# Moving parts of the shared expert's products and second matmuls into the routed experts' loop, and the order of the final additions

### What is the reference?

```python
logits = flat @ gate_w
scores = softmax(logits) + gate_b
_, topi = top_k(scores, K)                       # K = 2 of 16 experts
def per_expert(gid, w1, w3, w2):
    ...
    vals, idx = top_k(wm, capacity)              # capacity 320
    y = _swiglu(flat[idx], w1, w3, w2) * where(valid, vals, 0)[:, None]
...
out = zeros.at[idxs].add(ys)
shared = vmap(lambda w1, w3, w2: _swiglu(flat, w1, w3, w2))(sw1, sw3, sw2)   # S = 2, H = 256
out = out + shared.mean(0)
x = x + _layernorm(out)
```

### Which lines change?

Three of the twelve late products (numbers 4 to 6) are done by VectorE in the third expert. Half of the first group's second matmuls (parts 0 and 1, eight matmuls) are done by TensorE in the last expert but one, between the transposes for the last expert and that expert's own second matmuls; with fewer than three experts both are done behind the loop. GpSimd and SyncE read the number of experts on a semaphore of its own, ahead of the list of experts, and the two copies of the list come later on VectorE, for which the third of the first prefix matmuls goes to bank 6. At the end the last group's addition of choices comes ahead of the second group's statistics.

```diff
--- before.py
+++ after.py
@@ -42,7 +42,7 @@
 AHEAD = 4
 LISTS_AHEAD = 4
 UNROLLED = 8
-IN_SECOND = 4
+IN_EXPERT = {1: (0, 4), 2: (4, 7)}
 SCALED = (1, 2)
 BY_SCALAR = 2
 START = 4
@@ -236,7 +236,7 @@
 
 
         P_BANK, BASE_BANK = (4, 4, 7), 7
-        FIRST_BANK = (4, 2, 7)
+        FIRST_BANK = (4, 2, 6)
         G_BANK, U_BANK = (1, 2), (3, 5)
         UP_BANK = [3, 5, 6, 7, 0, 1, 2, 4] + [(3, 5, 0, 1)[u % 4] for u in range(HALF_UPS - 8 - LATE_UPS)] + [6] * LATE_UPS
 
@@ -315,6 +315,7 @@
         s_y1 = sem("expert_first_tile_copied")
         s_yl = [sem(f"y{g}_loaded") for g in range(B)]
         s_y3 = sem("choices_added")
+        s_n = sem("number_of_experts_ready")
         s_warm = sem("zero_rows_gathered")
         s_sum = sem("result_summed")
         s_n4, s_fin, s_out = sem("result_normed"), sem("result_ready"), sem("out_written")
@@ -439,8 +440,9 @@
                 at = slice(4 * q, 4 * q + 4)
                 sp.dma_start(by_partition(htab, 0, at), h[:, at, :]).then_inc(s_hw, 16)
 
+            sp.wait_ge(s_n, 1)
+            n = in_use(sp)
             sp.wait_ge(s_list, 1)
-            n = in_use(sp)
 
             def load_weights(j, k):
                 e = sp.value_load(elist_i[0:1, bass.ds(j, 1)], min_val=0, max_val=E - 1)
@@ -517,7 +519,7 @@
                 in_offset=bass.IndirectOffsetOnAxis(ap=zeros[:, 0:1].bitcast(i32), axis=0),
                 bounds_check=pool.to_reg(2 * N - 1), oob_is_err=False).then_inc(s_warm, 16)
             pool.wait_ge(s_warm, 16)
-            pool.wait_ge(s_list, 1)
+            pool.wait_ge(s_n, 1)
             n = in_use(pool)
 
             last_token, last_result = pool.to_reg(N), pool.to_reg(2 * N - 1)
@@ -991,7 +993,7 @@
             link(v.tensor_scalar(unflip[:], sign_i[:], -2147483648, None, ALU.bitwise_or))
 
             v.tensor_copy(R[:, CW:CW + 1], cst[:, C_CBASE:C_CBASE + 1])
-            v.tensor_copy(elist_i[:, E:E + 1], rank[:, E - 1:E])
+            v.tensor_copy(elist_i[:, E:E + 1], rank[:, E - 1:E]).then_inc(s_n, 1)
 
             find(5)
             link(v.scalar_tensor_tensor(at_place[:], rank[:], cst[:, C_PLACE:C_PLACE + 1], used[:], ALU.is_equal,
@@ -1015,10 +1017,7 @@
             v.scalar_tensor_tensor(R[:, 0:CW], aboves[:], offs[:, 0:1], tied[:], ALU.add, ALU.add).then_inc(s_R, 1)
             dv.wait_ge(s_spread, 1)
             v.tensor_scalar(e320[:, 0:E], bank[7][:, 272:272 + E], float(CAP), None, ALU.mult)
-            v.tensor_copy(elist_i[:, 0:E], bank[7][:, 272:272 + E]).then_inc(s_list, 1)
-            v.tensor_copy(elist[:], bank[7][:, 272:272 + E])
             link(v.tensor_tensor(gstart[:], off[:], cst[:, C_GBASE:C_GBASE + 1], ALU.add))
-            dv.wait_ge(s_list, 1)
 
             def compare(j, k):
 
@@ -1076,6 +1075,8 @@
             first_position(1)
             dv.wait_ge(s_G, 1 + START)
             first_position(2)
+            v.tensor_copy(elist_i[:, 0:E], bank[7][:, 272:272 + E]).then_inc(s_list, 1)
+            v.tensor_copy(elist[:], bank[7][:, 272:272 + E])
             first_index(1), first_index(2).then_inc(s_tok, 1)
             with dv.If(n > 2):
                 compare(2, 0)
@@ -1120,8 +1121,8 @@
                 for hb in range(HB):
                     dv.wait_ge(s_es, 2 * j + hb + 1)
                     v.tensor_tensor(gue[:, hb], sile[:, hb], bank[U_BANK[hb]][:, 0:CAP], ALU.mult).then_inc(s_eg, 1)
-                if j == 1:
-                    for at in range(IN_SECOND):
+                if j in IN_EXPERT:
+                    for at in range(*IN_EXPERT[j]):
                         product(at)
                 if j + LISTS_AHEAD < E:
                     with only(dv, n, j + LISTS_AHEAD):
@@ -1129,7 +1130,10 @@
 
             places(dv, n, expert)
 
-            for at in range(IN_SECOND, 4 * SU):
+            with dv.If(n < 3):
+                for at in range(*IN_EXPERT[2]):
+                    product(at)
+            for at in range(IN_EXPERT[2][1], 4 * SU):
                 product(at)
 
             def end_stats(b):
@@ -1147,7 +1151,7 @@
                 dv.wait_ge(s_yl[b], 32)
                 v.tensor_tensor(y[:, q, :], y[:, q, :], y[:, NT + q.start:NT + q.stop, :], ALU.add).then_inc(s_y3, 1)
 
-            add_choices(0), add_choices(1), end_stats(0), add_choices(2), end_stats(1), add_choices(3)
+            add_choices(0), add_choices(1), end_stats(0), add_choices(2), add_choices(3), end_stats(1)
             end_stats(2), end_stats(3), residual(0), residual(1), residual(2)
             dv.wait_ge(s_r[3], 2 * B - 1)
             for t in group_tiles(B - 1)[:2]:
@@ -1416,21 +1420,29 @@
             transpose_gathered(0, 0)
             ups(HALF_UPS - LATE_UPS, HALF_UPS)
 
+            pe.wait_ge(s_w2m, 1)
+
+            def down_part(c, k):
+                pe.wait_ge(s_gu, SU * c + k + 1)
+                for t in range(4 * c, 4 * c + 4):
+                    down(t, k)
+
             def expert(j, k):
                 expert_up(j, k)
                 with pe.If(j + LISTS_AHEAD < n):
                     prefixes(j + LISTS_AHEAD, k + LISTS_AHEAD)
                 with pe.If(j + 1 < n):
                     transpose_gathered(j + 1, (k + 1) % AHEAD)
+                    with pe.If(n < j + 3):
+                        with pe.If(n > 2) if k == 0 else nullcontext():
+                            pe.wait_ge(s_tok, j + 2 + START)
+                            down_part(0, 0), down_part(0, 1)
                 expert_down(j, k)
 
             repeated(pe, n, expert)
             pe.wait_ge(s_eg, 2 * n + START)
-            pe.wait_ge(s_w2m, 1)
-            def down_part(c, k):
-                pe.wait_ge(s_gu, SU * c + k + 1)
-                for t in range(4 * c, 4 * c + 4):
-                    down(t, k)
+            with pe.If(n < 3):
+                down_part(0, 0), down_part(0, 1)
 
             def downs(c):
                 for k in range(SU):
@@ -1442,7 +1454,8 @@
                     last = t_.matmul(sum_of(t), ident, y[:, t, :], start=False, stop=t in (3, 7, 11, 13, 15))
                 last.then_inc(s_sum, 1)
 
-            downs(0), downs(1), downs(2)
+            down_part(0, 2), down_part(0, 3)
+            downs(1), downs(2)
             down_part(3, 0)
             sums(0)
             down_part(3, 1), down_part(3, 2)
```

### What does the profiler show before the change?

How to read it: one execution, slowest core, us unless ns; L and a number is a source line. 1 busy time by engine, 2 the same in 40 slices (tenths; PEclk the granted TensorE clock), 3 DMA queues, 4 the chain that set the end, 5 groups by cost and what they waited for, 6 DMA issues and landing times. The chain is left out here.

```text
span 127.8 us, 2801 instructions
## 1 busy us (share of the span) xinstructions
PE 113.8 (89%) x851; PEld 87.2 (68%) x855; DVE 97.7 (77%) x476; ACT 61.8 (48%) x170; POOL 59.0 (46%) x82
## 2 busy tenths in 40 slices
PE   6999999999999998999899799999999699999400
PEld 2338876777797875777785466877776499999300
DVE  4797598896699999989899867779453399068982
ACT  2187358567359952445432523455444200772661
POOL 2283044655998320000000678787787882005770
PEclk9999999999999999999999999999999999999965
DMA  3991000000069380000000687264211200991036
GB/s 111 304 364 36 0 0 0 5 0 3 0 226 358 138 291 12 0 5 0 8 0 0 190 222 211 47 161 61 64 50 47 68 11 8 289 328 40 0 120 208
DMA packets 9894, 12.73 MB, mean 100 GB/s; under 512 B 1548, under 2 KB 7310, under 8 KB 9874
## 3 DMA queue, kind: packets, MB, share of 16 engines
q1 hardware_dynamic: 6962, 7.02, 17.5%
q0 software_dynamic: 1504, 3.71, 10.1%
q10 hardware_dynamic: 1408, 1.77, 3.9%
HBM read 7.60 MB, written 5.05 MB: 99 GB/s over the span
## 5 line engine op out<-in xcount | busy, mean ns | idle before, releaser
L472 POOL TENSOR_TENSOR rstd<-var,half 128x4 f32<-128x4 f32 x16 | 17.3, 1080 | 27.9 <-DVE var L755 18.9
L526 POOL DMA_INDIRECT xg<-htab,tok x13 | 13.5, 1036 | 29.1 <-DVE tok L1070 25.2
L656 ACT ACTIVATE gu<-bank 128x256 f32<-128x256 f32 x32 | 13.8, 442 | 18.8 <-PE bank L1252 18.7
L1247 PE MATMUL bank<-hT,w1s 128*128 128x256 f32 x64 | 20.2, 396 | 0.0
L1252 PE MATMUL bank<-hT,w3s 128*128 128x256 f32 x64 | 19.7, 390 | 0.0
L1174 PE MATMUL bank<-idle 128*128 128x512 bf16 x62 | 17.6, 429 | 1.4 <-DVE idle L761 1.3
L1288 PE MATMUL bank<-w2m,gu 128*128 128x128 f32 x128 | 15.1, 276 | 1.4 <-issue 1.4
L551 POOL DMA_INDIRECT ytab<-ye,dst x13 | 14.2, 1095 | 4.0 <-issue 3.0
L1288 PEld LDWEIGHTS bank<-w2m,gu 128*128 128x128 f32 x128 | 14.6, 192 | 1.8 <-issue 1.8
L657 ACT ACTIVATE upc<-bank 128x256 f32<-128x256 f32 x32 | 13.7, 444 | 0.0
L1174 PEld LDWEIGHTS bank<-idle 128*128 128x128 bf16 x66 | 6.9, 107 | 9.2 <-issue 4.8
(11 more groups left out here) (178 smaller groups left out, 216.9 us busy)
## 6 DMA issues: line engine op xcount, KB each, us to landing
ytab<-zeros POOLq DMA_DIRECT2D x8, 256.0 KB, 3.9
htab<-h SPq DMA_DIRECT2D x4, 264.0 KB, 2.6
y<-ytab SPq DMA_DIRECT2D x4, 256.0 KB, 5.3
y<-ytab ACTq DMA_DIRECT2D x4, 256.0 KB, 6.0
out<-x_in SPq DMA_DIRECT2D x3, 256.0 KB, 2.2
cst<-in_constants SPq DMA_DIRECT2D x1, 661.5 KB, 6.2
w1e<-in_L_ffn_ew SPq DMA_DIRECT2D x5, 128.0 KB, 2.3
w3e<-in_L_ffn_ew SPq DMA_DIRECT2D x5, 128.0 KB, 2.7
```

Of the source, the lines that this page charges most:

```text
L472: g_.tensor_tensor(rstd[k][:, q], var[k][:, q], half[:], ALU.pow).then_inc(s_r[k], 1)
L526: g_.indirect_dma_start(out=xg[:, place, :], out_offset=None, in_=htab[:, :], in_offset=bass.IndirectOffsetOnAxis(ap=rows_at, axis=0), bou ...
L656: s_.activation(gu[:, at, half_], bank[UP_BANK[u]][:, 0:256], ACT.Silu)
L1247: t_.matmul(bank[UP_BANK[u]][:, 0:256], w1s[:, k // HB, 128 * (k % HB):128 * (k % HB) + 128], hT[:, at:at + 256], start=True, stop=True)
```

### What were the times without the change?

| what | value |
|---|---|
| time, median of 3 (lowest to highest) | 129.59 us (129.34 to 129.73) |
| profiled execution: its time, its span | 129.55 us, 127.8 us |
| granted TensorE clock, mean | 0.98 |
| busy: PE (matmul) | 113.8 us (89%) |
| busy: DVE (VectorE) | 97.7 us (77%) |
| busy: ACT (ScalarE) | 61.8 us (48%) |
| busy: POOL (GpSimd) | 59.0 us (46%) |
| chain that ended last, by engine | PE 28%, DVE 11%, issue 2%, ACT 2%, POOL 1% |

### What did the forecast say?

TensorE was taken to set the pace behind the loop; 0.3 us from the moved matmuls and 0.3 us from the order of additions made 0.6 us less, forecast as 129.0 us, range 128.3 to 130.0 us.

### Faster or slower?

New time over old: 1.0316, so slower.

| | before | after |
|---|---|---|
| time, median (lowest to highest) | 129.48 us (129.34 to 129.73) | 133.7 us (133.51 to 133.86) |
| profiled execution's span | 127.8 us | 132.1 us |
| granted TensorE clock, mean | 0.98 | 0.957 |

The ratio is 1.0316, with a 95% interval of 1.0289 to 1.0344: slower by 3.2%, where 129.0 us was forecast.

The account below looks back on a forecast made before the run.

Parts of the forecast that it names:

- The two gaps behind the loop: TensorE's two issue gaps behind the expert loop, 0.68 and 0.75 us, were expected to stay as they were.
- The way to the other side: Skipped branches in TensorE's expert bodies and behind the loop cost issue gaps, giving about 130.4 us; chance of slower 0.19.
- TensorE gains 0.3 us net from the moved matmuls: Moving 1.8 us of matmuls into TensorE's loop delays the last expert about 1.5 us, for about 0.3 us net gain.
- the slack: Behind the loop, the first group's table rows are added 0.9 us before TensorE reaches its first sums.
- The order of the additions: At the end, the fourth addition ahead of the second group's statistics falls partly into a wait, saving 0.3 us.

### Why was the prediction wrong?

The main cause: the change put eight more matmuls into each of the eight bodies of TensorE's loop over the experts. That made TensorE's program longer, so that the jump out of the loop, from the fifth body to the loop's end, leads across two of the edges, 256 instructions apart, at which TensorE waits for instructions, where before it led across none. TensorE idled 4.34 us between the last expert's second matmuls and the shared experts' second matmuls, instead of 0.68 + 0.75 us, and the granted clock fell to half behind it (0.50 from 104 to 108 us), which made the next 88 matmul records take 12.69 us instead of 10.1 us. That is +2.9 us and +2.6 us, more than the whole measured loss of 4.2 us (129.48 to 133.7 us). Position alone does it: the kernel before with never-run matmuls in its loop bodies took 129.62 us, and 134.16 us when 33 more skipped instructions ahead of the loop shifted the same program; no work had been moved in either. The same moved work as in the change, with the extra code in one loop body instead of eight, took 129.80 us, and in six bodies 130.11 us.

Point by point:

- **The two gaps behind the loop "probably stay" (0.68 and 0.75 us).** This is the step that failed. They were carried over unchanged; in the changed kernel one gap of 4.34 us stood in their place. They were the time to get at instructions, and hang on where the loop's end lies. The profile showed the hint: the waits had "issue" as their releaser, and the second one came in the middle of a run of equal matmuls, after 10 records (each float32 matmul stands as two), with nothing there to wait for. With never-run matmuls in the loop bodies it came after 6 records instead, which by the compiled program is 256 instructions further on.
- **The way to the other side (branches cost an issue gap two or three times over, 130.4 us).** It named the right place and the wrong mechanism, and so was 3 us short. Skipped branches inside the loop cost nothing that can be seen: never-run matmuls in all eight bodies alone took 129.62 us against 129.44 us, within the interval. The way out of the loop costs it all. That a block of instructions is awaited there is inferred from the positions; the queue "q8 instruction" does not show it by itself. It has 9 packets of 16 KB in the changed kernel and 8 in the one before, for a TensorE program that has grown from 2032 to 2315 instructions, but it also has 9 in the kernel of 129.62 us, whose longest gap is 0.89 us. The Trainium skill, "Runtime: NRT & Kernel Launch", section "Instruction fetch mechanics", states that instructions come in blocks of 256 with sequential prefetch, and that a taken branch whose target is outside the current two blocks makes the engine fetch the target before it goes on. The trace agrees: the gap at the way out is 0.66 to 0.84 us where the jump out of the loop crosses no edge or one, and 3.88 to 4.37 us where it crosses two. The same section gives TensorE a memory of eight such blocks; that agrees with the loop's jump back, which brings no further packet (the queue has 8 packets in every kernel of up to 2067 instructions and 9 in every one of 2245 to 2348), but it did not save the jump forward.
- **The clock was left out.** The kernel had run at 1.00 from start to end of the matmuls, so no term was made for it. A pause of 4.32 us put behind the loop by one more wait, with no code added, brought the clock to 0.50 and the time from 129.44 to 134.66 us: 2.9 us by the pause and 2.0 us by slower matmuls. The Trainium skill, "TensorE: Matmul & The Clock Gate", Part 1, has the same two levels and says that an idle TensorE is what is throttled; the trace agrees, with 4.34 us of idle ahead of the fall.
- **TensorE gains 0.3 us net from the moved matmuls, and the last expert comes 1.5 us later.** This held. The last expert's second matmuls ended 1.1 us later, though the work ahead of the moved matmuls came 0.35 us earlier, so the moved matmuls delayed them by 1.5 us. Where the long gap was removed (the extra matmuls in one loop body only, same work at the same place), TensorE was through with the second matmuls ahead of its first sums at 111.7 us, against 112.4 us with the two moved parts put back behind the loop: 0.7 us, of which 0.3 us are shorter gaps (0.84 us instead of 0.66 + 0.47 us), so 0.4 us net.
- **The table's rows come 0.2 to 0.4 us later and eat part of the slack, "no more".** Mis-sized. Against the kernel before, the first group's rows were added 0.6 us later (112.15 instead of 111.54 us). But the rest of the change had brought them forward: with the two moved parts put back behind the loop they were added at 110.32 us, and with the extra matmuls in one loop body only at 112.17 us, 1.85 us later, and TensorE waited 1.25 us for them. The scatters did not stay back to back: two of them waited for ScalarE's result (idle of 0.78 and 0.58 us ahead of them instead of 0.30 us), and the last began 1.35 us later. So the moved matmuls, freed of the long gap, still lost: 129.80 us against 128.74 us. The work was moved ahead of the chain that ends that kernel, from the last expert through GpSimd's scatters to the table.
- **The order of the additions gives 0.3 us.** No run changes it alone, but the traces bear it out. From TensorE's first sums to the end of the span, all five kernels with the old order take 14.6 us, and the three with the new order in which TensorE waits for no rows take 14.3 us. Everything in the change but the moved second matmuls gave together 129.44 to 128.74 us (ratio 0.9963, 0.9934 to 0.9993), which is products, additions and the earlier number of experts.

Left open: where in the 4.3 us the time goes. A packet of the instruction queue takes 0.9 to 1.5 us, and in the changed kernel two of them begin in or near the gap, at 100.8 and 104.4 us; but two begin 3.5 us apart also in the kernel with never-run matmuls and a longest gap of 0.89 us (at 99.7 and 103.1 us), so they don't tell a long gap from a short one. Between the jump out of the loop and what follows TensorE also jumps back to the loop's head and, in a second round, forward over all eight bodies to the same end; which of the two forward jumps waits can't be seen. In the changed kernel the jump lands only 3 instructions behind the second edge, about as near as the count can tell. That the jump out is enough is shown by the two shifted kernels (the changed kernel and the one with never-run matmuls, each 33 instructions further on), where it crosses both edges clearly and the gaps are 4.37 and 3.88 us. A skipped branch across the second edge does part of it: behind never-run matmuls in the loop it gave a gap of 2.76 us and 132.24 us, against 129.62 us without it.

### What carries over to other kernels?

Code that is never run has a price where control flow jumps over it: before adding matmuls to the bodies of an unrolled loop, count the instructions of the engine's program between the exit and what follows, put work under a condition into the one body that needs it, and see that the way out crosses no more than one of the edges that stand 256 instructions apart. An idle time with "issue" as releaser, above all in a run of equal instructions, can be a sign that instructions are awaited; here it moved from the tenth record to the sixth when the program ahead of it grew. And when TensorE, where it sets the pace, idles some 3 to 4 us, add what the clock will cost behind it: here 1.2 us behind a gap of 2.76 us, and 1.5 to 2.6 us behind gaps of 3.9 to 4.4 us.

### What did the runs show of the hardware?

- 33 skipped instructions ahead of a loop moved a kernel from 129.62 us to 134.16 us, with no work changed.
- The jump back from the loop's end to its head, over some 560 to 820 instructions, and the jump forward again over all of them cost little together: the gap with them and the jump out of the loop in it was 0.66 us. Dear were only the ways out whose jump, or the skipped branch behind it, crossed the second of the two edges.
- The releaser that the profile names for a long gap can be an event that merely came last: VectorE's products were named for gaps of 2.76 to 4.37 us in five kernels; only in the one with a wait for the eighth product added behind the loop did TensorE wait for them.
- A gap of 2.76 us already brought the granted clock down for a stretch (0.74 from 100 to 104 us, 0.84 from 104 to 108 us), and gaps of 0.7 to 0.9 us, two of them 1 us apart, did not (1.00).
